# Loading a context tensor in two parts and spreading its layer-norm statistics over the waits of a self attention

**Profile.** How to read it: one execution, slowest core, us unless ns; L and a number is a source line. 1 busy time by engine, 2 the same in 40 slices (tenths; PEclk the granted TensorE clock), 3 DMA queues, 4 the chain that set the end, 5 groups by cost and what they waited for, 6 DMA issues and landing times.

```text
span 816.6 us, 12525 instructions
## 1 busy us (share of the span) xinstructions
PE 713.9 (87%) x4712; PEld 453.3 (56%) x4712; DVE 458.7 (56%) x1140; ACT 334.3 (41%) x496; POOL 287.0 (35%) x196
## 2 busy tenths in 40 slices
PE   1867679999999997879998999999999996667993
PEld 0555335555555553448996565565555553355883
DVE  6695946556765532466554665655666412667124
ACT  1622255554545553314222754544444442231340
POOL 4224053211222000201321668778787782001110
PEclk9966865999999999799999989999999998987998
DMA  6400200000000000210223000110010001000120
GB/s 197 150 2 1 62 1 0 1 13 13 13 1 14 13 13 12 85 45 34 83 75 79 0 22 20 32 32 12 23 31 13 13 13 51 1 1 26 52 77 12
DMA packets 23987, 27.31 MB, mean 33 GB/s; under 512 B 8957, under 2 KB 15589, under 8 KB 23933
## 3 DMA queue, kind: packets, MB, share of 16 engines
q1 hardware_dynamic: 23933, 26.59, 10.8%
HBM read 26.13 MB, written 0.28 MB: 32 GB/s over the span
## 4 chain that ended last, share of the span: by engine, by line
PE 68%; DVE 21%; DMA 4%; issue 2%; ACT 2%; SPq 1%; POOL 1%; DVEq 0%; ACTq 0%
PE PS L1678 17%; PE PS L1658 16%; PE PS L1628 9%; PE PS L1816 7%; PE PS L1801 7%; DMA craw<-in_ctx 4%; DVE mx L1126 4%; PE PS L1418 3%; DVE outs L1151 2%; PE PS L1410 2%; DVE cst L1249 2%; PE PS L1690 1%; PE PS L1595 1%; PE PS L1400 1%; PE PS L1773 1%
## 5 line engine op out<-in xcount | busy, mean ns | idle before, releaser
L1126 DVE TENSOR_REDUCE mx<-PS 128x1 f32<-128x500 f32 (+2 forms) x352 | 212.2, 649 | 112.4 <-PE PS L1628 111.1
L827 ACT ACTIVATE P<-PS 125x896 f32<-125x896 f32 x192 | 171.1, 918 | 177.9 <-PE PS L1658 163.9
L1628 PE MATMUL PS<-Kh,Qh 64*128 64x500 f32 (+1 forms) x448 | 129.6, 387 | 5.5 <-DVE mx L1126 2.5
L625 POOL TENSOR_TENSOR sums<-sums,P 125x896 f32<-125x896 f32 x48 | 101.3, 2109 | 36.7 <-ACT P L827 34.8
L1628 PEld LDWEIGHTS PS<-Kh,Qh 64*128 64x128 f32 x448 | 70.2, 195 | 77.9 <-issue 41.6
L655 POOL TENSOR_TENSOR wl<-we,wh 128x1024 fp32r<-128x1024 f32 (+1 forms) x16 | 30.0, 1882 | 214.9 <-DVE wh L1221 214.9
L1658 PE MATMUL PS<-Ql,Kh 64*125 64x448 f32 x384 | 99.9, 404 | 0.0
L604 POOL TENSOR_TENSOR Kl<-Y,Kh 128x750 fp32r<-128x750 f32 x16 | 29.1, 1824 | 159.8 <-ACT Y L806 119.2
L1658 PE MATMUL PS<-Qh,Kh 64*125 64x448 f32 x384 | 83.5, 372 | 0.0
L1678 PE MATMUL PS<-P,craw 125*64 125x448 f32 x384 | 82.8, 552 | 0.0
L1678 PE MATMUL PS<-P,XX 125*64 125x448 f32 x384 | 82.5, 551 | 0.0
(11 more groups left out here) (229 smaller groups left out, 973.2 us busy)
## 6 DMA issues: line engine op xcount, KB each, us to landing
we<-in_W SPq DMA_DIRECT2D x16, 256.0 KB, 2.7
rden<-inverses SPq DMA_DIRECT2D x28, 112.0 KB, 2.7
craw<-in_ctx SPq DMA_DIRECT2D x1, 3000.0 KB
Y<-in_ctxT SPq DMA_DIRECT2D x8, 375.0 KB, 3.1
we<-in_gp SPq DMA_DIRECT2D x8, 256.0 KB, 2.8
we<-in_up SPq DMA_DIRECT2D x8, 256.0 KB, 3.3
we<-in_dp SPq DMA_DIRECT2D x8, 256.0 KB, 2.6
wA<-in_a_li SPq DMA_DIRECT2D x3, 256.0 KB, 6.0
```

The costliest lines, as they stand in the source:

```text
L625: pool.tensor_tensor(sums[:, m % 2], sums[:, m % 2], P[:, 1, :, t, :], ALU.add).then_inc(pair_added, 1)
L827: sc.activation(P[:, n % 2, h2, :, :], PS[0:KP, 2 * h2:2 * h2 + 2, 0:HALF], ACT.Exp, scale=scale) \
L1126: v.tensor_reduce(dst, src, AX.X, ALU.max).then_inc(max_read[t], 1)
L1628: ins = pe.matmul(PS[:, max_bank(b, m, t), k * n:(k + 1) * n], q[:, r * 128:(r + 1) * 128], Kh[64 * t:64 * t + 64, b % 3, o:o + n], start= ...
```

**Old kernel.**

| what | us |
| --- | --- |
| time, median of 3 runs (lowest, highest) | 822.62 (817.22, 823.28) |
| time of the profiled execution | 818.36 |
| its span | 816.6 |
| TensorE busy | 713.9 (87%) |
| VectorE busy | 458.7 (56%) |
| ScalarE busy | 334.3 (41%) |
| GpSimd busy | 287.0 (35%) |

**Task.**

```python
def _mha(x, y, ...):
    xn = _ln(x, lnx_g, lnx_b)
    yn = _ln(y, lny_g, lny_b)
    q, k, v = xn @ wq, yn @ wk, yn @ wv          # 16 heads of 32
    a = softmax(q @ k.T * D ** (-0.5))
    ...                                          # causal: a = a * mask
    x_out = x + o @ li1_w + li1_b
    h = gelu(_ln(x_out, ln3_g, ln3_b) @ li2_w + li2_b)
    return x_out + h @ li3_w + li3_b
x = _ln(xx, ln1_g, ln1_b)
x = x + _mha(x, x, a1..., causal=True)
x = _ln(x, ln2_g, ln2_b)
return x + _mha(x, ee, a2..., causal=False)      # ee: the context, 8 x 1500 x 64
```

**Patch.** The order of loads, the division of the context's load, the place of its statistics, their arithmetic and the first use of ScalarE's functions change. One instruction per function is new on ScalarE (`load_table`).

```diff
-AHEAD = 4
+AHEAD = 6
+FIRST = 2
...
-        cst = sb("cst", [KP, KT, 6])
+        cst = sb("cst", [KP, BATCH * KT, 6])
...
-            for dst, name in ((w_q1, "a1_wq"), (w_k1, "a1_wk"), (w_v1, "a1_wv"), (w_a1[1], "a1_li2")):
+            for dst, name in ((w_k1, "a1_wk"), (w_q1, "a1_wq"), (w_v1, "a1_wv")):
                 sp.dma_start(dst, d[name]).then_inc(wA_loaded, 16)
-            for dst, name in ((w_a1[0], "a1_li1"), (w_a1[2], "a1_li3")):
-                sp.dma_start(dst.rearrange("p (c n) -> p c n", c=4),
-                             d[name].rearrange("(c p) n -> p c n", p=128)).then_inc(wA_loaded, 16)
+
+            def load_context(b0, b1, loaded):
+                for p in (slice(0, 112), slice(112, KP)):
+                    sp.dma_start(craw[p, b0 * KT:b1 * KT, :].rearrange("p (b k) c -> p b k c", b=b1 - b0),
+                                 d["ctx"].rearrange("b (p k) c -> p b k c", p=KP)[p, b0:b1]).then_inc(loaded, 16)
+
+            load_context(0, FIRST, craw_first)
             sp.dma_start(wk_raw[:, :, :], d["a2_wk"]).then_inc(heads_loaded, 16)
             sp.dma_start(wv_raw[:, :], d["a2_wv"]).then_inc(heads_loaded, 16)
             sp.dma_start(lny_g[:, :], d["lny_g"].partition_broadcast(128)).then_inc(heads_loaded, 16)
-            sp.dma_start(craw[:, :, :].rearrange("p (b k) c -> p b k c", b=BATCH), d["ctx"].rearrange("b (p k) c -> p b k c", p=KP)).then_inc(craw_loaded, 16)
+            load_context(FIRST, BATCH, craw_loaded)
+            sp.dma_start(w_a1[1], d["a1_li2"]).then_inc(wMLP_loaded, 16)
+            for dst, name in ((w_a1[0], "a1_li1"), (w_a1[2], "a1_li3")):
+                sp.dma_start(dst.rearrange("p (c n) -> p c n", c=4),
+                             d[name].rearrange("(c p) n -> p c n", p=128)).then_inc(wMLP_loaded, 16)
...
+            def load_table(k, func):
+                sc.activation(warm[:, k:k + 1], ones[:, :], func)
+
+            sc.wait_ge(consts_step, 1)
+            load_table(0, ACT.Exp)
             sc.wait_ge(params_loaded, 32)
...
             self_attention(0, 32 ** -0.5)
 
+            load_table(1, ACT.Gelu)
             mlp("L0_xattn_a1_", COL_A1_LI2)
...
+            load_table(2, ACT.Gelu)
             mlp("L0_xattn_a2_", COL_A2_LI2)
...
             move_fm([(xn[:, :], "L0_ffn_ln1_g", "L0_ffn_ln1_b")])
+            load_table(3, ACT.Exp)
             move_fm([(xh, "L0_ffn_ln2_g", "L0_ffn_ln2_b"), (xn[:, :], "L0_ffn_ln2_g", "L0_ffn_ln2_b")])
             gate(0)
...
             def context_stats(b):
-                for k in range(KT):
-                    ins = v.bn_stats(cst[:, k, :], craw[:, b * KT + k, :])
+                for k in range(b * KT, (b + 1) * KT):
+                    ins = v.bn_stats(cst[:, k, :], craw[:, k, :])
                 seq(ins)
-                w = slice(b * KT, (b + 1) * KT)
-                tt(cmean[:, w], cst[:, :, 1], cst[:, :, 4], ALU.add)
-                tt(ctmp[:, 0, w], cst[:, :, 1], cst[:, :, 4], ALU.subtract)
-                tt(ctmp[:, 1, w], cst[:, :, 2], cst[:, :, 5], ALU.add)
 
             def context_rstd(b0, b1):
 
                 w = slice(b0 * KT, b1 * KT)
+                tt(cmean[:, w], cst[:, w, 1], cst[:, w, 4], ALU.add)
                 seq(v.tensor_scalar(cmean[:, w], cmean[:, w], 0.5, None, ALU.mult))
-                seq(v.tensor_scalar(ctmp[:, 0, w], ctmp[:, 0, w], 0.5, None, ALU.mult))
-                tt(ctmp[:, 0, w], ctmp[:, 0, w], ctmp[:, 0, w], ALU.mult)
-                seq(v.scalar_tensor_tensor(ctmp[:, 0, w], ctmp[:, 1, w], 1.0 / CTX, ctmp[:, 0, w], ALU.mult, ALU.add))
-                seq(v.tensor_scalar(ctmp[:, 0, w], ctmp[:, 0, w], EPS, None, ALU.add))
+                tt(ctmp[:, 0, w], cst[:, w, 1], cst[:, w, 4], ALU.subtract)
+                seq(v.scalar_tensor_tensor(ctmp[:, 0, w], ctmp[:, 0, w], CTX / 4, ctmp[:, 0, w], ALU.mult, ALU.mult))
+                tt(ctmp[:, 0, w], ctmp[:, 0, w], cst[:, w, 2], ALU.add)
+                tt(ctmp[:, 0, w], ctmp[:, 0, w], cst[:, w, 5], ALU.add)
+                seq(v.tensor_scalar(ctmp[:, 0, w], ctmp[:, 0, w], 1.0 / CTX, EPS, ALU.mult, ALU.add))
                 rsqrt(crstd[:, w], ctmp[:, 0, w], ctmp[:, 1, w])
                 v.engine_nop().then_inc(stats_ready, 1)
...
-            def stats_of(*batches):
-                v.wait_ge(craw_loaded, 16)
-                for b in batches:
+            def rest_of_stats():
+                context_rstd(0, AHEAD)
+                for b in range(AHEAD, BATCH):
                     context_stats(b)
 
-            def rest_of_context():
-                stats_of(*range(AHEAD, BATCH))
-                context_rstd(AHEAD, BATCH)
-
-            def some_context(p):
-                if p < AHEAD // 2:
-                    stats_of(2 * p, 2 * p + 1)
-                elif p == AHEAD // 2:
-                    context_rstd(0, AHEAD)
+            def stats_of_pair(p):
+                if p == 0:
+                    v.wait_ge(craw_loaded, 32)
+                context_stats(FIRST + p)
 
             fold_key_norm()
-            self_attention(0, between=some_context)
-
-            mlp("L0_xattn_a1_li3_b", ta, rest_of_context, True)
+            v.wait_ge(craw_first, 32)
+            for b in range(FIRST):
+                context_stats(b)
+            self_attention(0, between=stats_of_pair)
+
+            mlp("L0_xattn_a1_li3_b", ta, rest_of_stats, True)
             layernorm(tc_, hat, False, True)
 
             affine(ta[:, :, :], hat[:, :, :], "L0_xattn_ln2_g", "L0_xattn_ln2_b")
             layernorm(ta, hat, True)
             tt(tb[:, :, :], ta[:, :, :], row("L0_xattn_a2_li1_b"), ALU.add)
+            context_rstd(AHEAD, BATCH)
             cross(0)
...
-            pe.wait_ge(wA_loaded, 6 * 16)
+            pe.wait_ge(wA_loaded, 3 * 16)
             self_attention(0)
+            pe.wait_ge(wMLP_loaded, 3 * 16)
```

More of the change, by code:

```diff
@@ L95, in build_program @@
         mask_causal = sb("mask_causal", [128, SEQ])
+        warm = sb("warm", [128, 4])
         ones64 = sb("ones64", [KP, CTX])
@@ L229, in build_program @@
         wB_loaded = sem("wB_loaded")
+        craw_first = sem("craw_first")
         craw_loaded = sem("craw_loaded")
+        wMLP_loaded = sem("wMLP_loaded")
         wL1_loaded = sem("wL1_loaded")
```

**Effect.** Change in run time: -1.5%.

The changed kernel took 809.18 us (median of 4 runs, 806.02 to 809.88) against 822.29 us before (817.22 to 823.28); the ratio is 0.9847, with a 95% interval of 0.9806 to 0.9888. The forecast was 807.5 us. In later timing on another occasion the same kernel gave 808.01 us against 823.33 us, ratio 0.982 (0.9795 to 0.9845). So 13.1 us are gained on the first occasion and 15.3 on the second.

A forecast was written before the change was run, and what follows sets the result against it. The prediction took VectorE to set the pace where the change acts. Its terms, 9.8 - 1 + 0.8 + 5.5, gave about 15 us of gain and a forecast of 807.5 us, with a range of 799 to 814.

The forecast's parts named there:

- The pairs: First self attention: VectorE's visits before the third output cost 5.1 us instead of 14.9, which gives 9.8 us.
- its reserve: Before the third output: the pipeline of the other engines may keep about 1 us of the 9.8 us gained.
- The start: Before the first projections: ScalarE's 1.28 us table load leaves the path, about 0.8 us gained after a small collision.
- The MLP: VectorE's context work there: two batches (3.3 us) and six batches' roots, 7.3 us instead of 12.8, so 5.5 us gained.
- the roots of six batches: In the MLP: roots that stay on VectorE there, put at about 4 us.
- The last roots: Ahead of the cross attention: some 3.5 us of roots move into a wait and give nothing.
- The risk of a worse clock: Before the cross attention: longer TensorE half clock gives back 20 us or more, ending near 832 us; slower by over 1%: 0.02.
- the sum of 15 us: Whole kernel: the gains 9.8 - 1 + 0.8 + 5.5, about 15 us.

**Why the prediction was right, and where its steps missed.**

The main cause of the measured 13 us is that VectorE's statistics and roots of the context no longer hold up the pairs of the first self attention and the MLP behind it. With two batches at each of the first two pairs and the roots at the third put back (and worked out once more in the MLP, so that its work on VectorE stays), the changed kernel took 813.09 us instead of 809.18 (808.01 on a later occasion), and VectorE's third output, its division for the third pair, came 6.6 us later. With the roots of batches 4 to 7 alone moved out of the MLP, the kernel before took 818.7 us instead of 822.83, ratio 0.9943 (0.9911 to 0.9975). With the new loads alone it took 820.26 us, ratio 0.9976 (0.994 to 1.0013), so the loads by themselves bring at most a small part; the new placement of the statistics needs them.

Point by point, by the first traces of both kernels:

- **The pairs.** The forecast was that VectorE's work on the context between the pairs, its visits, takes 5.1 us instead of 14.9 ahead of the third output and that the other engines keep 1 us of the gain, 8.8 in all. Between the first shift and the third output the changed kernel gains 10.48 - 1.54 = 8.9 us. The step held, and so did its reserve: VectorE waited 0.99 us ahead of the third output. In the second trace of the changed kernel the gain is 7.6 us, as the 16 score matmuls of the third pair took 3.25 us instead of 1.73. (The prediction calls the second visit the third; its sum has them right.)
- **The start, 0.8 us forecast.** It was 1.54 us. The statistics of the first two batches did overhang the key projection, as forecast, and VectorE took up the keys at 21.80 us. But TensorE's first four query matmuls took 1.91 us instead of 2.76, and that gave the rest; the granted clock is 1.00 in both traces there, so why they are faster stays open. The table load of 1.28 us on the way to the first projections was on the path, as forecast. The Trainium skill, page "ScalarE: Activation LUTs", section "What ACT_TABLE_LOAD costs", gives 1283 ns for the load, and this trace agrees (1.28 us). The section adds about 1380 ns of drain, and that is not seen here: in the kernel before, the next instruction started at 17.39 us, 0.01 after the load.
- **The MLP, 5.5 us forecast.** It was 18.39 - 13.60 = 4.8 us. The term that was mis-sized is the roots of six batches, which took 4.66 us, not about 4.
- **Missed: the tail of the self attention.** Between the third output and the last addition of the projection another 3.1 us were gained in these two traces, and the forecast had no term for it. The 32 matmuls of that projection took 3.66 us instead of 5.72. TensorE's timeline in the kernel before, in the changed kernel, and in the changed kernel with GpSimd's zeroing moved to its start:

```profile
67.69 5.72 PE L1418 MATMUL PS<-wA,big 128*112 128x128 f32 x32
```
```profile
56.15 3.66 PE L1435 MATMUL PS<-wA,big 128*112 128x128 f32 x32
```
```profile
57.47 5.51 PE L1437 MATMUL PS<-wA,big 128*112 128x128 f32 x32
```

  The work is the same, and the granted clock from the fourth output to that last addition is 0.61, 1.00 and 0.63. From the third output on the tail took 12.5 us before, 9.4 and 9.2 in the two traces of the changed kernel, and 12.95 in two kernels with the same instructions there (with the zeroing moved, and without the early table loads). So the change does not bring this gain in every execution; whether it makes it likelier stays open.
- **Missed: GpSimd's later normalising.** The forecast let the roots of the first batches slide behind the self attention at no cost but VectorE's own time. They release GpSimd's normalising at 70.20 us instead of 61.06, and it then held up two small VectorE instructions of the layer norm by 1.9 us, in all four traces with this placement. With the roots put back into the pairs GpSimd starts at 57.17 us and holds up neither.
- **The last roots, forecast free ahead of the cross attention.** Right: they ended at 95.5 us, and VectorE then waited 1.69 us for the queries. GpSimd holds them up as well (two instructions of 1.65 and 1.67 us), inside the wait.
- **The risk of a worse clock, 20 us or more before the cross attention.** It did not come there. In the two traces of the changed kernel the stretch ahead of the scores got a better clock, 0.84 and 0.83 against 0.71; with the zeroing moved it got 0.71 as before. A smaller loss of the same kind lies in the second self attention, 58.4 us instead of 52.6 in the two first traces. Since the kernel with the new loads alone shows 58.3 us too, this is not shown to be an effect of the change.

The terms read from the traces come to 8.9 + 1.5 + 4.8 + 3.1 - 1.8 = 16.5 us up to the cross attention, and the medians to 13.1 and, on the later occasion, 15.3. Without the tail's clock 13.4 us are left of the 16.5. The main mechanism was forecast rightly; that the sum of 15 us came so near was in part luck, since the roots (0.7 us too small), the normalising (1.8 us left out), the start (0.7 us too small) and the tail go both ways. How the rest divides between the stretches with two clocks can't be told from times without traces.

**What to carry to other kernels.**

A statistic that is needed late and worked on an engine that sets the pace of a pipeline should be spread in small pieces over all of its steps, not given to the first ones in bulk: with one batch of 1.62 us at each pair, instead of two batches and then the roots, the third output came 8.9 us sooner after the first shift. A share of the chain that a transfer holds is no price for it: here 31.7 us of load stood behind a wait of 0.99 us. The better load is still worth having where it lets other work begin earlier. When work is moved later, follow what it releases on the other engines, and see which instructions that will now meet.

**What the runs showed of the hardware.**

- **The same bytes over a third of the DMA engines, or over all.** The DMA view of the first 45 us (before) and 40 us (after) gives the mean busy share of the 16 engines in tenths, one digit for each fortieth of the time. The context of 125 partitions in one transfer (before), and in transfers of 112 and 13 partitions (after):

```profile
DMA  0299999999333333333333577753368334332000
```
```profile
DMA  0099999999999999999999999999960000000000
```

  With 125 partitions about 0.3 of the engines' time was used and the context landed at 38.77 us; split, the share stayed at 0.9 or more until all of the 7.1 MB of loads had landed at about 30 us. The Trainium skill, page "DMA: Bandwidth & Descriptors", section "Why a DMA increments its semaphore by 16 and not by 1", says that a DMA is given to the largest number of engines up to 16 that divides its slowest dimension. By that rule 125 gives 5 of 16, an estimate of 0.31, and 112 gives 16; the trace agrees. In the kernel with the new loads but the old statistics the queries of the cross attention came 1.0 us earlier, and its time, 820.26 us against 822.83, is not clear of no gain.
- **GpSimd can hold up a VectorE instruction until its own has ended, but not every one.** Whether it does can hang on a tenth of a microsecond: without the early table loads, with x landed at 4.19 us its normalising met a zeroing that started at 8.48 us, and took 4.39 us; in the changed kernel, with x landed at 4.08 us and the zeroing started at 8.62 us, it took 1.12 us. During that same zeroing, which ended at 12.17 us, a product and an addition over 112x512 took 0.69 us each, as elsewhere, while an instruction on four elements a row took 0.67 us instead of 0.17 and ended at 12.20 us. The statistics were not seen to be held up: those of two batches took 3.25 us with GpSimd idle and 3.27 us with it at work.
- **The same instructions get different granted clocks from trace to trace.** The second self attention took 52.0 to 52.6 us or 57.5 to 58.4 us, and with the changed placement the stretch from the fourth output to the first queries took 41.3 or 45.0 us. Of the kernel before 7 of 34 executions took 816.8 to 818.9 us and the others 820.3 to 826.4, which such differences would cover; no two traces of one kernel show it. One trace against another is to be compared stretch by stretch for that reason.
